# Adding gated output biases on GpSimd during the compressed tiles instead of on VectorE during the selected tiles

### What does this kernel compute?

```python
out_cmp = out_cmp @ proj_cmp_w + proj_cmp_b
out_slc = out_slc @ proj_slc_w + proj_slc_b
o = o @ proj_w + proj_b                      # windows
g = sigmoid(gelu(xs @ gate_w1 + gate_b1) @ gate_w2 + gate_b2)
out = g[..., 0:1] * out_cmp + g[..., 1:2] * out_slc + g[..., 2:3] * out_win
```

### What was edited?

VectorE's `gated_bias` and its three calls in the selected tiles are gone. GpSimd computes gate times bias into a scratch area (`hk` and `hv` in turn) and adds that to `x_tok`, for each of three branches in three groups of 3, 3 and 2 tiles: 18 operations per image, in the stream ahead of the window work. The inverse root of the next image's variances stands after the first branch. The gates now signal `gates_ready`, and `combine` waits for the last addition.

```diff
+            def gated_bias(b):
+
+                pool.wait_ge(gates_ready, b + 1)
+                if b == 0:
+                    pool.wait_ge(const_in, 48)
+                pool.nop(nofuse=True)
+                for i in range(3):
+                    if i == 1 and b + 1 < B:
+                        inverse_root(2 * b + 1)
+                    for j, (t0, t1) in enumerate(((0, 3), (3, 6), (6, NT))):
+                        tmp = (hv if (3 * i + j) % 2 else hk)[:, :, :].rearrange("p a m -> p (a m)")[:, 0:C * (t1 - t0)]\
+                            .rearrange("p (t c) -> p t c", c=C)
+                        shape = [128, t1 - t0, C]
+                        gp.tensor_tensor(tmp, rows[:, ROW_PROJ + C * i:ROW_PROJ + C * i + C].unsqueeze(1).to_broadcast(shape),
+                                         gtok[:, t0:t1, i:i + 1].to_broadcast(shape), ALU.mult).then_inc(bias_step, 1)
+                        pool.wait_ge(bias_step, 18 * b + 6 * i + 2 * j + 1)
+                        gp.tensor_tensor(x_tok[b % 2][:, t0:t1, :], x_tok[b % 2][:, t0:t1, :], tmp, ALU.add).then_inc(bias_step, 1)
+                    pool.wait_ge(bias_step, 18 * b + 6 * i + 6)
...
             for b in range(B):
                 h, prev = b + 1, b - 1
-                if h < B:
-                    inverse_root(2 * b + 1)
+                gated_bias(b)
...
-                link(ve.reciprocal(gtok[:, :, :], ge[:, :, :]))
-
-            def gated_bias(b, i):
-
-                for t in range(NT):
-                    last = ve.scalar_tensor_tensor(
-                        out=x_tok[b % 2][:, t, :], in0=rows[:, ROW_PROJ + C * i:ROW_PROJ + C * i + C],
-                        scalar=gtok[:, t, i:i + 1], in1=x_tok[b % 2][:, t, :], op0=ALU.mult, op1=ALU.add)
-                link(last)
+                ve.reciprocal(gtok[:, :, :], ge[:, :, :]).then_inc(gates_ready, 1)
...
             def combine(b, q):
 
+                if q == 0:
+                    dve.wait_ge(bias_step, 18 * b + 18)
...
-                    if t in (1, 3, 5):
-                        gated_bias(b, t // 2)
```

More of the change, by code:

```diff
@@ L464, in build @@
         hk_ready = sem("hk_ready")
-        gate_exp_ready = sem("gate_exp_ready")
+        gate_exp_ready, gates_ready = sem("gate_exp_ready"), sem("gates_ready")
+        bias_step = sem("bias_step")
         max_ready, prob_ready = sem("max_ready"), sem("prob_ready")
```

### Where does the old version spend its time?

The page is one execution under the profiler, slowest core; times in us unless marked ns, Lnnn a source line. Parts: engine busy times, 40 slices in busy tenths (PEclk is TensorE's granted clock), DMA queues, the critical chain, the costliest instruction groups (busy, mean ns, idle before and its releaser), DMA issues.

```text
span 819.7 us, 16911 instructions
## 1 busy us (share of the span) xinstructions
PE 664.9 (81%) x5198; PEld 499.0 (61%) x5198; DVE 518.5 (63%) x1757; ACT 428.0 (52%) x1259; POOL 238.3 (29%) x341
## 2 busy tenths in 40 slices
PE   2998799995789889588988946768797876999992
PEld 1684486653458556455855624554487866999981
DVE  4208478948867885865788577588866522455443
ACT  1227633663742564654255455335666554878861
POOL 3100052001014540201455020143415464554441
PEclk9999999997999999679999979776799897999996
DMA  8200000001000010000000800012003222354214
GB/s 304 90 0 27 1 6 2 2 1 51 2 1 6 15 32 31 2 1 2 5 15 30 243 27 0 2 27 60 30 9 120 60 67 60 80 151 126 67 46 168
DMA packets 36332, 40.27 MB, mean 49 GB/s; under 512 B 12165, under 2 KB 27797, under 8 KB 35957
## 3 DMA queue, kind: packets, MB, share of 16 engines
q1 hardware_dynamic: 30388, 27.70, 11.8%
q0 software_dynamic: 4704, 9.40, 3.5%
q10 hardware_dynamic: 1152, 2.10, 0.7%
HBM read 25.87 MB, written 15.17 MB: 50 GB/s over the span
## 4 chain that ended last, share of the span: by engine, by line
PE 41%; DVE 25%; issue 11%; ACT 9%; SPq 4%; POOL 3%; DMA 2%; DVEq 1%; ACTq 1%; another core or an unknown queue 1%; POOLq 0%
PE ps L1670 7%; PE ps L1730 6%; PE ps L1675 5%; PE ps L1787 5%; PE ps L1814 4%; DVE nmx L1194 4%; DVE t_tok L1319 3%; DVE x_tok L1179 3%; PE ps L1745 3%; DVE r_P L1204 2%; PE ps L1844 2%; PE ps L2090 2%; ACT R L918 2%; PE ps L2108 2%; ACT r_P L905 2%
## 5 line engine op out<-in xcount | busy, mean ns | idle before, releaser
L905 ACT ACTIVATE r_P<-ps,nmx 128x225 f32<-128x225 f32 (+1 forms) x192 | 85.9, 468 | 60.4 <-DVE nmx L1194 56.4
L1670 PE MATMUL ps<-ident,r_P 128*128 128x128 f32 (+1 forms) x384 | 61.4, 300 | 35.8 <-ACT R L918 15.7
L757 POOL DMA_INDIRECT xs_d<-pay,pos x64 | 68.0, 1062 | 65.5 <-DVE r_P L1204 43.6
L1670 PEld LDWEIGHTS ps<-ident,r_P 128*128 128x128 f32 (+1 forms) x384 | 48.7, 161 | 59.5 <-issue 31.8
L1194 DVE TENSOR_REDUCE nmx<-ps 128x4 f32<-128x900 f32 (+1 forms) x64 | 73.3, 1154 | 11.5 <-PE ps L1787 11.3
L1573 DVE TENSOR_TENSOR hv<-ps,x_sb 128x128 f32<-128x128 f32 x78 | 22.7, 291 | 91.4 <-remote 44.3
L779 POOL DMA_INDIRECT z_d<-xhatT,xrow_room x54 | 52.7, 976 | 76.0 <-DVE xhatT L1585 57.0
L731 POOL TENSOR_TENSOR r_gh<-r_gh,nmw 113x392 f32<-113x392 f32 (+1 forms) x20 | 15.5, 774 | 179.3 <-DVE nmw L1233 179.1
L2090 PE MATMUL ps<-xwin,wx_room 128*128 128x128 f32 x416 | 60.3, 289 | 5.4 <-issue 4.3
L681 POOL TENSOR_TENSOR rstd<-vpe,minus_half 128x8 f32<-128x8 f32 x8 | 13.3, 1660 | 167.0 <-DVE vpe L1138 167.0
L1745 PE MATMUL ps<-r_vc,w_sb 128*128 128x225 f32 x256 | 58.8, 375 | 0.0
(11 more groups left out here) (233 smaller groups left out, 1494.0 us busy)
## 6 DMA issues: line engine op xcount, KB each, us to landing
xrow_room<-xs_d SPq DMA_DIRECT2D x54, 65.0 KB
x_sb<-x SPq DMA_DIRECT2D x4, 512.0 KB, 3.9
w_sb<-w1k SPq DMA_DIRECT2D x1, 2048.0 KB, 9.8
w_sb<-w1v SPq DMA_DIRECT2D x1, 2048.0 KB, 14.2
w_sb<-fw SPq DMA_DIRECT2D x1, 2048.0 KB, 9.0
w_sb<-fw SPq DMA_DIRECT2D x4, 512.0 KB, 9.5
r_vw<-z_d SPq DMA_DIRECT2D x8, 256.0 KB
out<-x_tok ACTq DMA_DIRECT2D x8, 256.0 KB, 2.1
```

Of the source, the lines that this page charges most:

```text
L757: gp.indirect_dma_start(xs_d, bass.IndirectOffsetOnAxis(pos[:, NT * k + t:NT * k + t + 1], 0), pay[:, k, t, :], None).then_inc(scattered, 16)
L905: last = sc.activation(Pb[t % NRING][:, h, 0:m], bank(name)[:, (h % 2) * m:(h % 2) * m + m], ACT.Exp, bias=nmx[:, t % NRING, h:h + 1], acc ...
L1670: last = tr(bank(name)[0:m, k * j:k * j + k], src, ident[0:k, 0:k])
```

### How long did it take before?

| what | value |
|---|---|
| median of 3 runs | 827.18 us (825.55 to 829.29) |
| the profiled execution's own time | 821.52 us |
| its span in the profile | 819.7 us |
| PE busy | 664.9 us, 81% |
| DVE busy | 518.5 us, 63% |
| ACT busy | 428.0 us, 52% |
| POOL busy | 238.3 us, 29% |
| mean granted TensorE clock | 0.918 |

### What did the forecast say?

TensorE was taken to set the pace in the selected tiles, VectorE in the fourth image's. 13 us won less 1 us for GpSimd beside VectorE left 12 us: about 815 us, range 805 to 822.

### Faster or slower?

Change in run time: +1.1%.

The kernel with the change takes 836.09 us (median of 10 runs, 830.9 to 839.76), the kernel before 826.13 us (10 runs, 824.19 to 831.86). The ratio is 1.0107 with a 95% interval of 1.0075 to 1.014: 10 us slower, where 815 us had been forecast. The profiled execution took 836.03 us, with a span of 834.0 us at a mean granted clock of 0.900.

The account below looks back on a forecast made before the run.

Parts of the forecast that it names:

- The gain in the selected tiles: Selected tiles: without the bias TensorE sets the pace; about 2, 3, 3 and 5 us by image, 13 us in sum.
- GpSimd has the time: Compressed tiles: 18 operations an image, an estimated 13 to 15 us, fit before the first window work.
- VectorE has slack in the compressed tiles, so I take 1 us off in all: Compressed tiles: VectorE, 28.09 of 42 us busy, shows gaps of 0.21 us beside GpSimd; price 1 us in all.
- The rival that was named: In the score-to-division loop, each of 72 GpSimd operations holds VectorE up 0.3 us: 22 us, giving 836 us; chance 0.05.

### Why was the prediction wrong?

**The main cause.** GpSimd's bias work holds VectorE up: of VectorE's plain `tensor_scalar` operations from SBUF to SBUF in float32 (the divides and the normalisation among them) only one gets through for each operation of GpSimd. The bias work has operations of 0.61 to 1.05 us with at most 0.1 us between them, and twelve of VectorE's operations fell into one such run in each of the first three images. In the first, four divides took 3.98 us instead of 1.08, and eight normalisations 6.65 us instead of 2.13. TensorE had one wait of 8.0 us from this, and the compressed tiles grew from 44.0 to 52.9 us. Over four images these stages grew by 25.1 us, against 12.9 us won in the selected tiles. With GpSimd's operations added and the bias left on VectorE as well, the kernel took 851.52 us, 26.6 us over the kernel before. With the bias left out on both engines and the new order kept, it took 819.27 us, 5.7 us under the kernel before.

**The gain in the selected tiles: right at its place.** The prediction expected 13 us, because TensorE is nearly full in this stage and takes over as its limit. Measured in the profile: 12.9 us, and TensorE is busy for 40.84 of 42.80 us of the first image's stage. By image it was 2.0, 2.3, 4.9 and 3.7 us, where 2, 3, 3 and 5 had been expected: that the sum fits so closely is partly luck, as the third image gave 1.9 us more and the fourth 1.3 us less.

**What the gain is worth in the whole: less than 13 us.** With the bias left out on both engines the kernel took 819.27 us against 824.93, 5.7 us less, though its selected tiles were 13.1 us shorter. In the second image's compressed tiles TensorE ran the same 220 matmuls in 40.97 instead of 36.06 us, at a granted clock of 0.80 instead of 0.91. Over whole executions the clock was 0.904 to 0.908 against 0.911 to 0.919. The prediction had no term for that.

What lowers the clock stays open. A fuller TensorE in the stage ahead does not explain it alone: with the bias work done on both engines the first image's selected tiles were as before (TensorE busy for 41.29 of 44.90 us), and the compressed tiles behind them ran at 0.79 all the same. In the kernel before, those of the third image ran at 0.80 too. The new order, which all changed kernels share, was not tested apart from this. Nor do the parts add up: 26.6 us lost with the bias work on both engines and 5.7 us won with it on neither would make 20.9 us lost by the change, and 10 us were measured. The part after the last `combine`, where no bias work runs in any kernel, took 218.5 us before, 220.4 after, 223.6 with no bias work and 228.8 with it on both engines. These are readings of one execution each.

**GpSimd has the time: right.** The prediction let the bias work fit in front of the window work. In the first image it was over 28 us before the first window operation, and the inverse root started at once when its input came. GpSimd was busy for 17.26 us of the first image's stage; less the root's 1.66 us and one window operation of 0.84 us, 14.8 us are the bias work, within the 13 to 15 us of the estimate.

**"VectorE has slack in the compressed tiles, so I take 1 us off in all": the step that failed.** This is the price of GpSimd working beside VectorE. It was put at 1 us, and the compressed tiles grew by 25.1 us. The mechanism was seen, as gaps of 0.21 us in VectorE's divides beside GpSimd, but its size was taken from the wrong row. Those gaps stood beside indirect DMAs, which GpSimd prepares; the bias operations hold VectorE for their full 0.61 to 1.05 us. The row that would have sized it is GpSimd's own duration, 0.84 us for one operation of 113x392: times the operations of VectorE that meet it. Twelve meetings at 0.87 us instead of 0.25 give 7.4 us for an image, and VectorE's busy time in the first image's stage did rise by 8.1 us (30.09 to 38.20), the rest of it in the divides that met GpSimd's first six operations. Nor did the slack help: 28.09 of 42 us busy is a mean over the stage, and the twelve operations stood together, ahead of an eviction for which TensorE waits.

**The rival that was named came true, its number by luck.** It held that each GpSimd operation holds VectorE up, and gave 836 us; 836.09 us was measured. It took 0.3 us for each of 72 operations, 22 us, against the full 13 us won, which is not how the time is made up. In the first image six operations ran while VectorE mostly read PSUM and cost 0.6 us together, and the twelve others cost 7.4 us, 0.6 us each. VectorE's busy time in the compressed tiles rose by 34.8 us over four images, not by 22, and of the 13 us only 5.7 us showed where GpSimd's work was left out.

**The form of the operation decides.** The Trainium skill, "SBUF — State Buffer", section "Who interferes with whom", says that a VectorE operation in a 2-port mode, in which it also takes the pair of ports that it shares with GpSimd, and a GpSimd operation exclude each other for the whole instruction, and that `tensor_scalar` can enter such a mode, but not in the form that also writes out its accumulator. For VectorE the runs agree with both: each plain `tensor_scalar` of the twelve ended 0.08 to 0.14 us behind the GpSimd operation beside it, and in the accumulating form four divides took 1.47 us beside GpSimd, where the plain ones took 3.98. With the same sums in GpSimd operations of 0.40 to 0.46 us, the twelve VectorE operations took 5.5 us instead of 10.5 and the kernel 826.57 us, level with the kernel before. The page adds that issue order decides who is blocked; here GpSimd, with its operations at most 0.1 us apart, kept its 0.84 and 1.00 us, and VectorE did all of the waiting.

**Left open.** Placing the bias work where VectorE has no plain `tensor_scalar` on SBUF was not tried. Nor was it settled how much of the 25.1 us is VectorE being held up and how much is TensorE's clock. VectorE's busy time in the compressed tiles rose by 8.1, 10.4, 9.6 and 6.7 us, 34.8 us in all. The divides and normalisations make up about 26 us of it, and the eight operations that scale tokens into `pay`, which met GpSimd's first six operations in the last three images, about 3 us in each of these (4.68 us instead of 1.66 in the second). Yet in the third image the stage grew by only 3.2 us. Its clock was 0.80 before the change too, and TensorE was busy for 41.30 of its 53.20 us, so more of VectorE's delay may have fallen where TensorE had work; this was not tested.

### What carries over to other kernels?

Before work moves to GpSimd, list what VectorE does in those microseconds. Each plain SBUF-to-SBUF `tensor_scalar` in float32 that meets it costs up to the length of one GpSimd operation, so price it by GpSimd's durations and by the number of meetings. If the work must overlap, try it in short operations: here that took the kernel from 10.0 us over the kernel before to 1.6 us over it, by medians. And a gain in one stage is not yet a gain in the whole: read the granted clock of the stages that follow.

### What did the runs show of the hardware?

- VectorE's plain float32 `tensor_scalar` on SBUF advances by one for each GpSimd operation: twelve against twelve operations in 10.4 us, and one every 0.46 us when GpSimd's were cut to 128x128.
- GpSimd's operations are not stretched by the meetings: 0.83 and 1.00 us with VectorE on PSUM, 0.84 and 1.00 us against the divides.
- VectorE's eviction from PSUM kept its 0.68 us beside GpSimd, and the four accumulating divides took 1.47 us beside GpSimd, as against 1.48 us alone in the tile before (68.99 to 70.47 us).
- On GpSimd the product of two broadcast operands took 0.83 us for 128x384, the sum of two full ones 0.99 us.
